# Expert 0's first four tiles from three of four batches, beside the routing of the last, in an attention and mixture-of-experts kernel

## What was changed

Tiles 0 to 3 (`FROZEN = 4`) become tiles of expert 0 filled with tokens of batches 0 to 2 (`EARLY = 3`) alone. If expert 0 has fewer than 512 of them, `short` slots stay padding and its tokens of batch 3 start at slot 512; where it has more, the rest follows in later tiles. Their slot lists are loaded and gathered once the scatters of batches 0 to 2 are in, and batch 3's scatters are issued behind the four gathers. The ranks, score transposes and bias rows of batch 3 are placed inside tiles 0 and 1 on TensorE, with PSUM banks of their own. The table is built with the tiles across partitions and not on one, and comes to `tile_tab` by two transfers. Expert 1's weights are split beside tiles 2 and 3. Rows of batch 3 in `xn_d` are first set to zero by one transfer more at the start. Buffers of the two stages share memory. The upper bound of tiles grows from 80 to 84.

```diff
+FROZEN = UNROLL
+EARLY = NB - 1
-TILES = -(-(TOKENS * TOP_K // P + E - 1) // UNROLL) * UNROLL
+TILES = -(-(TOKENS * TOP_K // P + E - 1 + FROZEN) // UNROLL) * UNROLL
...
+            sp.dma_start(xn_d[EARLY * N:TOKENS, :].rearrange("(r p) h -> p r h", p=P),
+                         zero_rows.unsqueeze(1).broadcast_to([P, RT, H])).then_inc(S["pad_out"], 16)
...
+                if b == EARLY:
+                    sp.wait_ge(S["scat"], 16 * RT * TOP_K * EARLY)
+                    for k in range(FROZEN):
+                        sp.dma_start(gslot[:, k, :], slot_d[k * P:(k + 1) * P, :]).then_inc(gslot_in[k], 16)
+                        sp.dma_start(aslot[:, k, :], slot_d[k * P:(k + 1) * P, :]).then_inc(aslot_in[k], 16)
                 sp.wait_ge(S["xn2_done"], RT * (b + 1))
...
+            sp.wait_ge(S["words_done"], 1)
+            for row in range(2):
+                sp.dma_start(tile_tab[0:1, row, :], words[0:TABLE, row:row + 1]).then_inc(S["table_in"], 16)
+            sp.wait_ge(S["table_in"], 32)
+            sp.wait_ge(S["scat"], 16 * RT * TOP_K * NB)
+            for T in range(1, UNROLL):
+                k = (T + 3) % UNROLL
+                sp.wait_ge(gathered[k], 16)
+                tile = field(sp, word(sp, 1, T), "slots_3")
+                sp.dma_start(gslot[:, k, :], slot_d[bass.ds(tile * P, P), :]).then_inc(gslot_in[k], 16)
...
-            scatter(NB, NT * TOP_K)
-            pool.wait_ge(S["scat"], 16 * NT * TOP_K)
-            pool.sem_inc(S["slots_done"], 1)
-            pool.wait_ge(S["xn2_out"], 16 * NB)
-            pool.wait_ge(S["acc_out"], 16 * NB)
+            scatter(EARLY, NT * TOP_K)
+            pool.wait_ge(S["xn2_out"], 16 * EARLY)
+            pool.wait_ge(S["ctxT_ps"], NB)
...
-            gather(0, 0)
+            for T in range(FROZEN):
+                gather(T, T)
+            scatter(NB, NT * TOP_K)
+            pool.wait_ge(S["xn2_out"], 16 * NB)
+            pool.wait_ge(S["acc_out"], 16 * NB)
+            for T in range(1, FROZEN):
+                if T + 2 >= FROZEN:
+                    gather(T + 2, (T + 2) % UNROLL)
+                add(T - 1, T - 1)
             pool.wait_ge(S["table_done"], 1)
...
@@ scalar @@
+            high_x(0, 0)
+            exponentials(EARLY)
+            routed(EARLY)
+            for T in range(FROZEN):
+                step(T, T)
             act.wait_ge(S["table_done"], 1)
...
@@ tensor, step(T, k) @@
                 gate_up(T, k, 0, buf)
-                if not known(T):
+                if known(T):
+                    scores_across(EARLY)
+                else:
                     tr_h(T - 1, (k - 1) % UNROLL)
                 tr_x(T + 1, (k + 1) % UNROLL)
+                if known(T):
+                    bias_rows(EARLY)
+                if known(T, 2) and T == 1:
+                    pe.wait_ge(S["bo_done"], NT)
                 gate_up(T, k, 1, buf)
...
             tr_x(0, 0)
+            rank(EARLY)
+            for T in range(FROZEN):
+                step(T, T)
+            pe.wait_ge(S["table_in"], 32)
             pe.wait_ge(S["table_done"], 1)
...
@@ vector @@
                 ins.then_inc(S["hot_done"], 1)
+                if b == EARLY:
+                    low_x(0, 0)
...
+                if b == EARLY - 1:
+                    link(V.tensor_scalar(short[:], ps_cnt[:, 0:1], -1.0, float(FROZEN * P), ALU.mult, ALU.add))
+                    link(V.tensor_scalar(short[:], short[:], 0.0, None, ALU.max))
...
+                if b == EARLY - 1:
+                    send(V.tensor_tensor(slot0_e[:, 0:1], slot0_e[:, 0:1], short[:], ALU.add))
+                    link(V.tensor_tensor(fill[:, 0:1], fill[:, 0:1], short[:], ALU.add))
...
-            (46 lines that build the table on one partition, with add_bias(NB - 1, r) among them)
+            dve.wait_ge(S["rank_ps"], NB)
+            V.tensor_tensor(til_i[:], ps_cnt, fill[:], ALU.add).then_inc(S["cnt_read"], 1)
+            dve.wait_ge(S["cnt_read"], 1)
+            link(V.tensor_scalar(til_i[:], til_i[:], 7, None, ALU.arith_shift_right))
+            link(V.tensor_scalar(til[:], til_i[:], 1.0, None, ALU.max))
+            link(V.tensor_tensor_scan(cum[:], ones[:, 0:E], til[:], 0.0, ALU.mult, ALU.add))
...
+            low_x(1, 1)
+            for r in range(RT):
+                add_bias(EARLY, r)
...
+            gate(0, 0, 0)
...
+            table_words()
+            step(1, 1)
+            step(2, 2)
+            step(3, 3)
+            dve.wait_ge(S["table_in"], 32)
             dve.wait_ge(S["table_done"], 1)
-            low_x(0, 0)
-            for T in range(UNROLL * SURE):
+            for T in range(FROZEN, UNROLL * SURE):
                 step(T, T % UNROLL)
```

More of the change, by code:

```diff
@@ L87, in xattn_moe_kernel @@
         ps_rw = ps_m[:, 128:128 + HC * E]
+        ps_cnt = ps_m[:, 192:192 + E]
         ps_ok = ps_bd[0][:, 0:RT]
-        ps_scT = ps_t[0][0:BD_ROWS, :]
+        ps_scT = [ps_t[0][0:BD_ROWS, :]] * EARLY + [bank67[1][0:BD_ROWS, :]]
+        ps_bias = [[ps_bd[r % 2] for r in range(RT)]] * EARLY + [[bank67[0][:], banks[1][:], bank67[1][:], ps_m]]
         ps_x, ps_h = banks
@@ L117, in tile_sb @@
                 n *= d
-            t = nc.alloc_sbuf_tensor_at(name, shape, dt, offset=free[0])
-            free[0] += -(-n // 64) * 64
-            return t
+            free[0] = offset + n
+            return nc.alloc_sbuf_tensor_at(name, shape, dt, offset=offset)
+        free = [at]
+        def tile_sb(name, shape, dt=fp32):
+            return placed(name, shape, free[0], dt)
+        w = tile_sb("w", [P, 2, 2, HC, WIDE], f32r)
+        xg_at = free[0]
         xg = tile_sb("xg", [P, UNROLL, H])
+        xh_at = free[0]
         xh, xl = tile_sb("xh", [P, 2, H], f32r), tile_sb("xl", [P, 2, H], f32r)
+        gu_at = free[0]
         gu = tile_sb("gu", [P, GU])
@@ L127, in xattn_moe_kernel @@
         hb = tile_sb("hb", [P, 2, D])
+        hh_at = free[0]
         hh, hl = tile_sb("hh", [P, 2, D], f32r), tile_sb("hl", [P, 2, D], f32r)
+        yb_at = free[0]
         yb = tile_sb("yb", [P, 2, H])
[L132 to L136, removed]
+        x_sb = placed("x_sb", [P, NT, H], at + half_bytes)
+        ctxT, qT, kT = tile_sb("ctxT", [P, N]), tile_sb("qT", [P, N]), tile_sb("kT", [P, N])
+        wq_sb, wk_sb = tile_sb("wq_sb", [P, C]), tile_sb("wk_sb", [P, C])
+        wqT, wkT = tile_sb("wqT", [P, C]), tile_sb("wkT", [P, C])
+        rw_sb = tile_sb("rw_sb", [E, H])
+        bd_raw = tile_sb("bd_raw", [BD_ROWS, H])
+        junk = nc.alloc_sbuf_tensor_at("junk", [P, RT, N], mybir.dt.bfloat16, offset=free[0])
+        ctx_sb = placed("ctx_sb", [P, NT, C], xg_at)
+        A = placed("A", [P, RT, N], xh_at)
+        sim = placed("sim", [P, 2, RT, N], gu_at)
+        xn2T = placed("xn2T", [P, RT, N], hh_at)
+        work = placed("work", [P, 2, N], yb_at)
         rwT = sb("rwT", [P, HC * E])
         rb_sb = sb("rb_sb", [P, E])
-        bd_raw = sb("bd_raw", [BD_ROWS, H])
         bd_sb = sb("bd_sb", [BD_ROWS, H], f32r)
@@ L144, in xattn_moe_kernel @@
         slot0_e = sb("slot0_e", [P, E])
+        fill = sb("fill", [P, E])
+        short = sb("short", [P, 1])
         token_id = sb("token_id", [P, NT], i32)
@@ L147, in xattn_moe_kernel @@
         eps_c = sb("eps_c", [P, 1])
[L148 to L151, removed]
         minus_big = sb("minus_big", [P, 1])
@@ L202, in xattn_moe_kernel @@
         base_out = xn2
[L204 to L216, removed]
+        near = sb("near", [P, 5])
+        turns = sb("turns", [P, 2, E])
+        til_i = sb("til_i", [P, E], i32)
+        til, cum, room = sb("til", [P, E]), sb("cum", [P, E]), sb("room", [P, E])
+        spare = hotv[:].rearrange("p r k e -> p (r k e)")
+        past, held = (spare[:, i * 5 * E:(i + 1) * 5 * E].rearrange("p (t e) -> p t e", e=E) for i in range(2))
+        which, block_at = sb("which", [P, 5]), sb("block_at", [P, 5])
+        move, flag = sb("move", [P, 4]), sb("flag", [P, 8])
+        total_i = sb("total_i", [P, 1], i32)
+        words = sb("words", [P, 2], i32)
         S = {}
@@ L236, in word @@
         def word(eng, row, T):
+            if known(T, FROZEN) and row == 0:
+                return 0
             cell = tile_tab[0:1, row, T:T + 1] if isinstance(T, int) else tile_tab[0:1, row, bass.ds(T, 1)]
@@ L604, in scale_y, with split_first @@
                               aslot[:, k, 1:2].bitcast(fp32)).then_inc(S["y_done"], 1)
+            def split_first(h):
+                act.wait_ge(S[f"raw_in{h}"], 2 * RAW[h])
+                for c in range(HALF * h, HALF * (h + 1)):
+                    nc.scalar.copy(w[:, 1, 0, c, :], raw_w[:, c, :]).then_inc(S["hi_done"], 1)
             def split_high(own, when):
@@ L628, in step @@
                     scale_y(T - 1, (k - 1) % UNROLL)
-                split_high(own, "late")
+                if not known(T, FROZEN):
+                    split_high(own, "late")
+                elif T >= FROZEN - 2:
+                    split_first(T - (FROZEN - 2))
```

(185 more changed lines are left out.)

121 lines of the change are left out of this document (27 added, 94 removed).

## The computation

```python
# x [4, 512, 512], ctx_512 [4, 512, 128]; 2048 tokens of 512 values
x = x + _L0_xattn_ref(ctx_512, _layernorm(x), Wq, Wk, gamma_raw)
#   sim = Q K^T per batch; threshold at the 153rd largest of each row; sigmoid, masked,
#   made symmetric, mixed with layernorm(x)
x = x + _L0_ffn_ref(_layernorm(x), ...)

def _L0_ffn_ref(...):              # E = 16 experts, TOP_K = 4, D = 512
    logits = x @ router_weight.T + router_bias
    top_val, top_idx = jax.lax.top_k(logits, TOP_K)
    top_val = softmax(top_val)
    gate_up = x @ gate_up_proj[e] + gate_up_proj_bias[e]      # 512 -> 1024
    gate, up = gate_up[..., ::2], gate_up[..., 1::2]
    gate = jnp.minimum(gate, 7.0)
    up = jnp.clip(up, -7.0, 7.0)
    out = ((up + 1.0) * gate * sigmoid(1.702 * gate)) @ down_proj[e] + down_proj_bias[e]
    return sum over e of score[token, e] * out
```

## Baseline

| | before |
|---|---|
| median of 3 runs | 970.09 us |
| profiled execution | 970.89 us, span 969.2 us |
| TensorE (PE) matmul busy | 777.6 us, 80% |
| VectorE (DVE) busy | 617.8 us, 64% |
| ScalarE (ACT) busy | 398.8 us, 41% |
| GpSimd (POOL) busy | 343.0 us, 35% |
| mean granted TensorE clock | 0.87 |

### Profiler output for the unedited kernel

The page is one execution under the profiler, slowest core; times in us unless marked ns, Lnnn a source line. Parts: engine busy times, 40 slices in busy tenths (PEclk is TensorE's granted clock), DMA queues, the critical chain, the costliest instruction groups (busy, mean ns, idle before and its releaser), DMA issues.

```text
span 969.2 us, 16996 instructions
## 1 busy us (share of the span) xinstructions
PE 777.6 (80%) x3556; PEld 626.2 (65%) x3557; DVE 617.8 (64%) x1082; ACT 398.8 (41%) x659; POOL 343.0 (35%) x383
## 2 busy tenths in 40 slices
PE   4354462544179999999999999999999999999980
PEld 2024241424058888887888887887788878888870
DVE  3786787674737575577666676577667576775540
ACT  3957749232024242334524344344433244342220
POOL 1522484852613233233332332333333233232220
PEclk9565565555579999999999999999999999999995
DMA  8301130813115455376574655656666354732335
GB/s 278 134 0 44 44 44 2 173 48 105 44 45 166 97 140 125 65 203 181 114 190 108 169 165 133 176 172 163 186 165 175 89 129 135 218 64 47 65 54 184
DMA packets 70128, 117.32 MB, mean 121 GB/s; under 512 B 28672, under 2 KB 30976, under 8 KB 69952
## 3 DMA queue, kind: packets, MB, share of 16 engines
q1 hardware_dynamic: 30368, 77.62, 24.0%
q0 software_dynamic: 18336, 38.35, 20.7%
q10 hardware_dynamic: 21312, 0.16, 1.3%
HBM read 87.98 MB, written 32.31 MB: 124 GB/s over the span
## 4 chain that ended last, share of the span: by engine, by line
PE 67%; DVE 11%; ACT 6%; issue 5%; POOL 2%; DMA 2%; another core or an unknown queue 2%; SPq 1%; DVEq 1%; ACTq 0%; POOLq 0%
PE gate_up_ps L784 37%; PE bank L784 19%; ACT junk L486 3%; PE bank L766 3%; PE bank L774 3%; POOL slot_rows L360 2%; PE gate_up_ps L688 2%; PE gate_up_ps L717 1%; DVE A L966 1%; PE gate_up_ps L731 1%; DMA bd_raw<-_ffn_down_proj_bias_dram 1%; DVE w L1187 1%; DVE gu L1162 1%; DVE x_sb L971 1%
## 5 line engine op out<-in xcount | busy, mean ns | idle before, releaser
L784 PE MATMUL gate_up_ps<-w,xh 128*128 x1152 | 363.3, 397 | 1.7 <-DVE xl L1151 1.7
L411 POOL DMA_INDIRECT acc_rows<-yb,aslot x72 | 128.5, 1785 | 439.9 <-ACT yb L603 434.7
L784 PEld LDWEIGHTS gate_up_ps<-w,xh 128*128 128x128 f32 x1152 | 211.7, 189 | 42.8 <-issue 2.1
L784 PE MATMUL gate_up_ps<-w,xl 128*128 x576 | 226.1, 392 | 0.0
L784 PE MATMUL bank<-w,hh 128*128 x576 | 180.6, 395 | 8.5 <-DVE hl L1156 8.2
L596 ACT ACTIVATE sg<-gc 128x512 f32<-128x512 f32 x72 | 45.6, 634 | 214.5 <-DVE gc L1166 214.5
L1162 DVE TENSOR_TENSOR gu<-gate_up_ps,bgu 128x1024 f32<-128x1024 f32 x72 | 88.1, 1224 | 70.4 <-PE gate_up_ps L784 69.6
L784 PEld LDWEIGHTS bank<-w,hh 128*128 128x128 f32 x576 | 107.8, 189 | 37.0 <-issue 15.4
L1156 DVE TENSOR_TENSOR hl<-bank,hh 128x512 fp32r<-128x512 f32 x72 | 49.5, 688 | 120.3 <-ACT hh L590 120.3
L784 PEld LDWEIGHTS gate_up_ps<-w,xl 128*128 128x128 f32 x576 | 108.5, 188 | 23.5
L1187 DVE TENSOR_TENSOR w<-raw_w,w 128x1536 f32 x60 | 103.2, 1760 | 28.6 <-issue 19.7
(11 more groups left out here) (198 smaller groups left out, 819.2 us busy)
## 6 DMA issues: line engine op xcount, KB each, us to landing
raw_w<-_L_ffn_gate_up_proj_dram SPq DMA_DIRECT2D x64, 512.0 KB
raw_w<-in_L_ffn_down_proj_dram SPq DMA_DIRECT2D x64, 256.0 KB
bgu<-n_gate_up_proj_bias_dram SPq DMA_DIRECT2D x16, 512.0 KB
x_sb<-in_x_dram SPq DMA_DIRECT2D x4, 1024.0 KB, 11.4
xn_rows<-xn SPq DMA_DIRECT2D x4, 1024.0 KB
acc_rows<-xn SPq DMA_DIRECT2D x4, 1024.0 KB
gslot<-slot_rows ACTq DMA_DIRECT2D x75, 1.0 KB
xg<-xn_rows,gslot POOLq DMA_INDIRECT x74, 4.9
```

The source lines that it names most:

```text
L411: pool.indirect_dma_start(acc_d, bass.IndirectOffsetOnAxis(aslot[:, k, 0:1], 0), yb[:, k % 2, :], None, compute_op=ALU.add).then_inc(S["ad ...
L784: last = nc.tensor.matmul(out_ps, lhs[:, rows], w[:, bass.ds(buf, 1), part, c, cols].rearrange("p a d -> p (a d)"), start=(m == 0), stop=( ...
```

## Timing with the edit

Change in run time: -3.3%.

The changed kernel took 936.24 us (median of four runs, 935.5 to 937.12) against 968.36 us before (four runs, 966.61 to 971.19). The ratio is 0.9671, 95% interval 0.9647 to 0.9695: 32.1 us faster. The profiled execution of it took 935.5 us, its span is 933.6 us, 35.6 us shorter than the one shown of before. The part of that difference that lies ahead of batch 3's logits (the router's outputs) is spread between executions, as shown at the end.

The account below looks back on a forecast made before the run. The prediction took TensorE to wait for a serial chain of batch 3's routing, 16 scatters, tile 0's slot list and gather. 35 us earlier, partly given back, left 29 us: 970 - 29, near 942 us, 932 to 956 in 8 of 10 cases.

Parts of the forecast that it names:

- What held tile 0: Ahead of tile 0: routing of batch 3, its 16 scatters, slot list, gather; last scatter at 264.6 us as the table ends.
- The first product: Tile 0 on TensorE: its first product moves from 273.51 to about 238.5 us, 35 us earlier.
- What was given back: Around tile 0's gate: VectorE's batch 3 scores, bias rows and table hold down(0) until near 260 us; 29 us gained.
- The low clock: First products of tile 0: 12 cost 4.73 us first and 2.72 later, so it may be paid for somewhat longer.
- Tile 4: Behind batch 3's scatters, ending near 264 us: its gather is there near 271, before its transpose at about 278.
- a further lap of 36 us: Tile loop, strongest way to slower: padding adds a tile at a multiple of four, giving 978 us; slower overall 0.09.
- expert 0 has six or seven tiles: Tiles 0 to 3: three quarters of expert 0's tokens come near or over 512 slots, so few slots are padding.
- The sum: Whole kernel: 970 - 29, near 942 us.

## Afterwards

### Why the prediction was right, and where it was short

**The main cause.** Before the change TensorE had almost nothing to do between batch 3's routing and the first product of tile 0, which came 39.6 us behind batch 3's logits (the router's outputs). The change gives it four tiles that do not need batch 3, so that the first product comes 4.9 us behind those logits. That is 34.7 us earlier; from the first product to the end the kernel takes 1.7 us longer, which leaves 33.0 us beside the 32.1 us between the medians. With the scatters put ahead of the four gathers again, and tile 0's first steps behind the routing, the kernel took 966.54 us, 30.3 us more than the changed kernel's 936.24 and 1.1 us less than the 967.64 us of the kernel before in the same session. Its span was 32.0 us longer, and its first product 32.0 us later.

**What held tile 0.** The prediction named the chain of routing, scatters, slot list and gather, with the tile table ending at the same time. Both chains were there, the last scatter landing at 264.56 and the table ending at 264.82 us. With batch 3's scatters left out of the kernel before, only 7.0 us went (960.6 us), as the table, 20 us on VectorE, still stood ahead of tile 0. With the quicker table kept and only the order undone, 1.1 us of the gain was left. Neither the scatters nor the table alone was worth the change.

**The first product.** It was forecast near 238.5 us, 4.6 us behind the logits of that trace (233.94), and came 4.9 us behind them.

**What was given back.** This is the term that was sized wrong. It was forecast that VectorE's rest of batch 3 (scores, bias rows, table) would hold the first product of tile 0's down weights, called down(0), until near 260 us, 21.5 us behind tile 0's first product. That would give back some 6 of 35 us and leave a gain of 29 us. down(0) started at 254.13, 17.9 us behind the first product, where it had been 15.5 us before: 2.4 us were given back. Nor was it VectorE's work that took them. TensorE waited only 0.99 us for VectorE's gate in this stretch (1.17 us before) and not at all ahead of down(0). What came in was TensorE's own work for batch 3, between the two halves of tile 0's gate_up products. TensorE's timeline there (start, length, instruction), before:

```profile
278.07 0.60 PE L766 MATMUL bank<-ident,xg 128*128 128x128 f32 x4
278.43 0.71 PE L784 MATMUL gate_up_ps<-w,xh 128*128 x2
...
289.00 0.62 PE L784 MATMUL bank<-w,hh 128*128 x2
```

and after:

```profile
241.48 0.67 PE L762 MATMUL bank<-ident,dense_s 128*80 128x128 f32 x4
...
243.84 0.63 PE L844 MATMUL gate_up_ps<-w,xh 128*128 128x512 f32 x2
```

Between the two halves there are now 2.36 us of score transposes, tile 1's transposes and bias rows where there were 0.36 us: 2.0 us more. The low clock ahead of it adds 0.7 us, and the rest up to down(0) takes 0.3 us less.

**The table's place.** Between the gate and the low split of h, for which down(0) waits, VectorE did the rest of the table in 2.4 us (250.31 to 252.70). The split was ready at 253.37, 0.8 us ahead of down(0), so at this length the rest of the table holds nothing up. Beyond that slack its length counts: with the table made 12.6 us longer at this place the kernel took 949.88 us, 13.6 us more, and TensorE waited 11.74 us for the split. By that run, had the table kept its old length in the new order, some 13 of the 32 us would have been lost. The quicker table is thus no cause of its own, but a condition of the gain.

The old table worked on one partition: its largest operations took 1.54 us for 1344 elements, and the trace has 53 operations in all. The new one has 30, with at most 80 elements on each of 128 partitions, 0.23 us. The Trainium skill (VectorE: DVE Perf Modes, "Why tensor_reduce can't reduce along partition axis") says that the lanes are independent pipelines that stream along the free dimension. By that a table spread over partitions costs the elements of one partition. The rows agree: 84 elements on one partition also took 0.23 us.

**The low clock.** It was said that it may be paid for somewhat longer. It was, by little: the first twelve products took 5.3 us from 236.21 to the start of what follows them, against 4.6 before. In windows of the changed kernel (length, busy us and count of PE, PEld, DVE, ACT, POOL, then clock, DMA share, GB/s) the granted clock is 0.50 (1.2 GHz) up to 240 us and 1.00 (2.4 GHz) from 242 us on, with TensorE busy all the time from 236 to 242 us:

```profile
236.00:240.00 4.00, 4.00 (x12) 3.23 (x12) 3.62 (x17) 0.00 (x0) 0.27 (x1) 0.50 0.06 26
...
242.00:244.00 2.00, 1.77 (x11) 1.36 (x10) 0.65 (x2) 1.06 (x2) 1.39 (x3) 1.00 0.02 1
```

**Tile 4.** It was forecast that its rows would be there near 271 and its transposes come at about 278. The rows came at 270.1, but the transposes were due at 269.2: a wait of 0.94 us where 7 us of room had been seen. down(0) came 5.9 us earlier than forecast, and these transposes stand 15.1 us behind it and not 18. The wait costs nothing that can be measured. With batch 3's scatters left out of the changed kernel it took 936.51 us.

The landing of the last scatter took 2.15 us from its issue, 0.97 us of which GpSimd was busy. The Trainium skill (DMA: Bandwidth & Descriptors, "Anatomy of one DMA — SWDGE (gpsimd) path") gives a fixed cost of about 2.0 us for a transfer issued by GpSimd, most of it the wait until the write is confirmed. The length of this row agrees; how it divides, no row here shows.

**Tiles and laps.** The tiles run four to a lap. It was feared that the padding adds a tile where the sum is a multiple of four, and so a further lap of 36 us. It did not come: 72 tiles ran before and after. The prediction read from the place of expert 2's weight splits that expert 0 has six or seven tiles, so that four of them can be filled from three batches. These splits start 59.0 and 69.1 us behind down(0) before and 60.4 and 70.0 us after, at 9.1 us a tile in the same tiles, so expert 0 got no further tile. The padding slots themselves were not counted.

**The sum.** 942 us were forecast and 936.24 measured, 5.8 us less. 1.7 us of that are the median before (970.09 in the first three runs, 968.36 with the fourth), and about 1 us is the sum itself, as 970 less 29 is 941 (and the time with a further lap 977 and not 978). The other 3.1 us are the gain, 32.1 and not 29 us, with the give-back put too high. All three made the forecast too high.

### What to carry to other kernels

Where a serial chain of small steps stands between two stages, look for work of the later stage that needs only part of the earlier one, even at the price of a fixed assignment and some padding. Before moving one chain, time the one beside it: here the last scatter and the table ended within 0.3 us of each other. Taking away the scatters alone won a fifth of what moving the work did, and the quicker table without the new order 1.1 us. And an operation that nobody waits for still costs its length, beyond what slack there is, if a split that TensorE waits for stands behind it in VectorE's queue: of 12.6 us put in there, 11.7 us became a wait.

A chain of waits is not a price list: in the changed kernel it runs for 21 us through scatters that could be left out without any gain, as it enters them from a wait of 0.94 us.

### What the runs showed of the hardware

The stage ahead of the tiles is not the same length in each execution of one program. Up to batch 3's logits the kernel before and the one without batch 3's scatters have the same instructions; the logits came at 233.94 us in one and at 229.09 in the other. 2.9 of the 4.85 us arise in batch 2, between its first transpose and its one-hot sums. In the longer execution ScalarE came late there to two copies that TensorE waits for, and the profile cannot name what it waited for. Chain of waits (start, length, what):

```profile
181.48 6.45 another core or an unknown queue
187.96 0.59 ACT xn2T L516
188.54 3.67 another core or an unknown queue
```

In the other execution ScalarE stood idle 2.43 and 1.87 us ahead of the same two copies, for TensorE's transposes. Executions of the kernel before spread from 964.58 to 971.45 us, so part of any difference of a few microseconds between two single traces can be this, the 2.6 us by which the changed kernel's logits came earlier among them: the changed kernel and its three variants, one execution of each, had them between 231.32 and 232.15 us. What ScalarE waited for was not tried.

While VectorE ran the eight long operations on one partition that made the table longer, a scatter took GpSimd 1.27 us and not 0.97. GpSimd's timeline with the longer table:

```profile
254.98 1.27 POOL L395 DMA_INDIRECT slot_rows<-payload,slot_i  x1 [0.31 <-issue]
256.56 1.28 POOL L395 DMA_INDIRECT slot_rows<-payload,slot_i  x1 [0.30 <-issue]
```

No run here tells whether the kind of operation or its place in memory makes that.
